# Hand-loaded activation tables and a new order of the weight splits in a two-block macaron transformer kernel

## The diff under test

The activation table set is loaded by an instruction at the head of each stage (and twice a chunk in the second attention); a hand-written load takes away all automatic ones. In the dense feed-forward ScalarE writes the high part of the next gate/up tile right behind the GELU, ahead of the down tile, and GpSimd writes the low part of the next gate/up tile ahead of that of the down tile. The loading order on SyncE is unchanged.

```diff
 # feed_forward, GpSimd
                     with pool.Fori(0, pairs - 1) as h:
                         for b in range(2):
+                            gu_low_part(first + h + 1, b)
                             dn_low_part(first + h, b)
-                            gu_low_part(first + h + 1, b)
 # feed_forward, ScalarE
+                nc.scalar.preload_act_table(func)
...
-                def values(n, b):
+                def values(n, b, more=True):
                     act.wait_ge(gu_done[b], n + 1)
                     act.wait_ge(prod_done[b], n)
                     nc.scalar.activation(acted[b][:], gate[b], func).then_inc(acted_done[b], 1)
+                    if more:
+                        gu_high_part(n + 1, b)
                     dn_high_part(n, b)
                     act.wait_ge(prod_done[b], n + 1)
                     nc.scalar.activation(h_high[b][:], prod[b][:], ACT.Copy).then_inc(h_high_done[b], 1)
...
                         for b in range(2):
                             values(first + h, b)
-                            gu_high_part(first + h + 1, b)
                     for b in range(2):
-                        values(last, b)
+                        values(last, b, more=False)
 # head of ScalarE's part in dequantise, layernorm, experts, route and attention
+                nc.scalar.preload_act_table(ACT.Exp)     # dequantise and attention
+                nc.scalar.preload_act_table(ACT.Sqrt)    # layernorm
+                nc.scalar.preload_act_table(ACT.Silu)    # experts
+                nc.scalar.preload_act_table(ACT.Tanh)    # route
 # second attention, in each chunk
+                        nc.scalar.preload_act_table(ACT.Sqrt)
                         act.wait_ge(sums_done, c + 1)
...
+                        nc.scalar.preload_act_table(ACT.Exp)
                         in_high_part(c, 0, 0)
```

## What the kernel has to compute

```python
x = x + 0.5 * ffn0(layernorm(x))     # tanh-GELU gate * up, then down; 2048 wide; weights unpacked from 4-bit codes
x = x + attn0(layernorm(x))          # grouped-query, causal, 16 heads of 128
x = x + 0.5 * ffn0(layernorm(x))     # the same weights again
x = x + 0.5 * ffn1(layernorm(x))     # 32 experts of width 176, top 6, and a shared one of 352; SiLU
x = x + attn1(layernorm(x))          # RMS-normed q and k, mixed channel shifts, 16 sequence shifts
x = x + 0.5 * ffn1(layernorm(x))

gelu  = jnp.tanh(0.7978845608028654 * (gate + 0.044715 * gate ** 3)) * gate * 0.5 + gate * 0.5
inter = gelu * up
out   = jnp.einsum('tn,hn->th', inter, Wd)
```

## The kernel as it stood

| what | value |
|---|---|
| measured, median of 3 | 3283.75 us |
| the profiled execution's own time | 3281.14 us |
| its span | 3279.3 us |
| TensorE (PE) busy | 2751.8 us, 84% |
| VectorE (DVE) busy | 2139.0 us, 65% |
| ScalarE (ACT) busy | 2008.4 us, 61% |
| GpSimd (POOL) busy | 1164.8 us, 36% |
| table loads at L698 (experts) | 125, 160.4 us in all, 1283 ns each |
| table loads at L491 and L481 (dense feed-forward) | 56 and 8, 71.8 and 10.3 us |
| TensorE in the stretch 206 to 1300 us | busy 982.91 of 1094 us, granted clock 0.97 |

### One profiled run, no edit

One profiled execution on the slowest core, in us unless ns is written; L12 is line 12 of the kernel. 1 busy time (PEld: TensorE's weight loads), 2 busy tenths in 40 slices (PEclk: granted clock), 3 DMA queues, 4 the chain that ended last, 5 costly groups with the idle time before them and its releaser, 6 DMA issues. The chain is left out here.

```text
span 3279.3 us, 51583 instructions
## 1 busy us (share of the span) xinstructions
PE 2751.8 (84%) x13056; PEld 2165.7 (66%) x13056; DVE 2139.0 (65%) x2937; ACT 2008.4 (61%) x3911; POOL 1164.8 (36%) x977
## 2 busy tenths in 40 slices
PE   0599979889887999488888879989899894888887
PEld 0477757777775777266666657768687672666665
DVE  9433358678673333588888747657475665888887
ACT  2366647667674665277777556666666552777775
POOL 5344412222233444155555331211313111555554
PEclk9899989999998999699999989999999996999999
DMA  5133211011011332144433220111112000434333
GB/s 161 56 92 92 86 34 37 27 32 34 26 35 56 91 91 69 30 120 123 123 119 121 74 69 26 52 38 35 54 32 63 27 22 27 123 119 122 121 122 113
DMA packets 177671, 237.40 MB, mean 72 GB/s; under 512 B 21405, under 2 KB 111645, under 8 KB 177181
## 3 DMA queue, kind: packets, MB, share of 16 engines
q1 hardware_dynamic: 175456, 230.64, 23.6%
q10 hardware_dynamic: 2176, 6.29, 0.5%
HBM read 227.91 MB, written 8.95 MB: 72 GB/s over the span
## 5 line engine op out<-in xcount | busy, mean ns | idle before, releaser
L615 POOL TENSOR_TENSOR acted_f<-acted_f,w_all_f 128x512 f32<-128x512 f32 x254 | 329.1, 1295 | 527.6 <-ACT acted_f L698 303.8
L735 DVE TENSOR_TENSOR gu_low_f<-gu_raw_f,gu_high_f 128x256 fp32r<-128x256 f32 x381 | 384.6, 1034 | 160.4 <-ACT gu_high_f L689 158.7
L1152 POOL TENSOR_TENSOR wi_low_a<-w_in_a,wi_high_a 128x256 fp32r<-128x256 f32 (+1 forms) x98 | 101.7, 1038 | 525.3 <-ACT wi_high_a L1391 525.3
L1422 ACT ACTIVATE probs_a<-probs_a,minus_peak_a 128x256 f32<-128x256 f32 (+1 forms) x512 | 239.2, 470 | 26.7 <-DVE minus_peak_a L1568 26.7
L1152 POOL TENSOR_TENSOR wo_low_a<-w_out_a,wo_high_a 128x256 fp32r<-128x256 f32 x128 | 120.7, 943 | 352.8 <-ACT wo_high_a L1396 352.8
L512 DVE TENSOR_TENSOR prod_f<-acted_f,banks 128x512 f32<-128x512 f32 x128 | 88.0, 688 | 227.7 <-ACT acted_f L491 227.7
L649 PE MATMUL bank<-h_high_f,dn_high_f 128*128 128x512 f32 x254 | 110.4, 435 | 119.4 <-DVE h_low_f L750 119.4
L640 PE MATMUL banks<-xn_low_f,gu_high_f 128*128 128x512 f32 x508 | 199.2, 392 | 0.0
L639 PE MATMUL banks<-xn_high_f,gu_high_f 128*128 128x512 f32 x508 | 198.9, 392 | 0.0
L641 PE MATMUL banks<-xn_high_f,gu_low_f 128*128 128x512 f32 x508 | 198.4, 391 | 0.0
L417 POOL TENSOR_TENSOR gu_low_f<-gu_raw_f,gu_high_f 128x512 fp32r<-128x512 f32 x128 | 171.7, 1343 | 73.2 <-ACT gu_high_f L481 73.2
(11 more groups left out here) (292 smaller groups left out, 8839.1 us busy)
## 6 DMA issues: line engine op xcount, KB each, us to landing
gu_raw_f<-in_ffn_gu SPq DMA_DIRECT2D x381, 128.0 KB, 2.0
gu_raw_f<-ffn_weights SPq DMA_DIRECT2D x128, 256.0 KB, 2.6
w_all_f<-combine_rows SPq DMA_DIRECT2D x127, 256.0 KB, 3.6
dn_raw_f<-in_ffn_down SPq DMA_DIRECT2D x127, 256.0 KB, 3.5
dn_raw_f<-ffn_weights SPq DMA_DIRECT2D x128, 128.0 KB, 2.0
w_out_a<-in_attn_o SPq DMA_DIRECT2D x128, 128.0 KB, 2.1
w_qk_a<-in_attn_qk SPq DMA_DIRECT2D x64, 256.0 KB, 2.6
w_in_a<-in_attn_q SPq DMA_DIRECT2D x66, 128.0 KB, 2.0
```

Source lines behind the costliest of these rows:

```text
L615: nc.gpsimd.tensor_tensor(acted[i][z].unsqueeze(1), acted[i][z].unsqueeze(1), w_all[z, bass.ds(n & 1, 1)], ALU.mult).then_inc(weighted[i], 1)
L735: nc.vector.tensor_tensor(gu_low[j][:], gu_raw[j][:], gu_high[j][:].bitcast(F32), ALU.subtract).then_inc(gu_split[j], 1)
L1152: nc.gpsimd.tensor_tensor(low, raw, high.bitcast(F32), ALU.subtract).then_inc(done, 1)
L1422: last = nc.scalar.activation(row, row, ACT.Exp, bias=minus_peak[b][:, i, s:s + 1], accum_out=total[b][:, i, s:s + 1])
```

## On the chip

New time over old: 1.0708, so slower.

The changed kernel takes 3519.76 us in the median of four runs (3516.19 to 3524.42), against 3284.27 us before. The ratio is 1.0708, 95% interval 1.0677 to 1.0739: slower by 235 us. The profiled execution took 3516.19 us, its span is 3514.4 us.

A forecast was written before the change was run, and what follows sets the result against it. The prediction took TensorE to bound the dense feed-forward at 4.08 us a tile, until the new order closes a ring of about 6.4. Sum: 3284 + 263 - 22 = 3525 us, range 3450 to 3575.

The forecast's parts named there:

- down low part: Dense feed-forward: GpSimd's write of the down tile's low part, put at 0.74 us of each tile's wait.
- gate/up low part: Dense feed-forward: GpSimd's write of the next gate/up tile's low part, put at 1.39 us of each tile's wait.
- This ring: Dense feed-forward: each tile waits for splits, down load and gate/up load in turn, about 6.4 us against 4.08.
- high part and handover: Dense feed-forward: ScalarE's gate/up high part at 0.62 us, then the handover at 0.07, in each tile's wait.
- from the down low part's end to the gate/up issue: Dense feed-forward, loading queue: put at 0.69 us, or 1.11 where the queue turns its loop.
- landing: Dense feed-forward: time for an issued gate/up load to land, put at 2.6 us of each tile's wait.
- 14 of 16: Dense feed-forward: tiles per chunk held to the longer period, in 8 chunks: 112 x 2.35 = 263 us more.
- What the tables bring: Whole kernel, 22 us off: 10 at dense feed-forward seams or stage heads, about 10 in experts, layernorms and attention a few.
- The reason for so little: Experts: behind the dropped 1.28 us load, ScalarE still waits 0.97 us for TensorE before the second SiLU.
- the rest of the turn: Experts: from the second SiLU on through third gate/up split, product and hidden split to TensorE; under 0.1 us returns.
- the seams of the dense feed-forward: Dense feed-forward: one table load of 1.28 us saved at each of 8 seams or stage heads, 10 us.
- the experts' return: Experts: 125 loads worth 160 us dropped, but less than 0.1 us a turn comes back, about 10 us in all.

## Afterwards

### Why the prediction was right

**The main cause.** The dense feed-forward used to run at 4.08 us a tile, set by TensorE. With the new orders the gate/up load of one buffer waits in the SyncE queue behind the down load of the other, that down load waits for the down low part, and GpSimd writes it behind the next gate/up low part, which needs the gate/up load before. This ring takes 6.7 us a tile. Shown: with both new orders and the hand-written tables kept, and only the gate/up loads issued a pair ahead of the down loads, the period went back to 4.08 us and the kernel took 3250.9 us in place of 3519.8. ScalarE's wait for these loads was 10.3 us before, 499.2 after, and 4.3 with the loads ahead.

**That a ring closes, and through which steps.** The forecast had each gate/up load wait in turn for the other buffer's high part, low part, down low part and down load. Right. The timeline after shows each step handing to the next, 6.60 us in one round. With GpSimd's order kept alone the kernel took 3486.3 us; with ScalarE's alone, 3388.6 us by a shorter ring of 5.3 us. Each of the two is a single run.

**Its length.** Forecast 6.4 us, measured 6.7. Two terms were mis-sized. The down low part was taken as 0.74 us, as in the kernel before, where it began ahead of VectorE's split of the hidden values. In its new place it begins behind that split and waits for it, and takes 1.19, so 0.45 more. The gate/up low part was taken as 1.39 us and counts 1.24, so 0.15 less, as it no longer begins behind that split. The other terms held within 0.2 us: high part and handover 0.71, from the down low part's end to the gate/up issue 0.69 or 1.11, landing 2.64 to 2.77. With ScalarE's order put back the down low part took 0.74 us again and a step 6.27.

**How many tiles are in it.** Forecast 14 of 16 in a chunk, and a cost of 263 us (a tile was put at 2.35 us more, where 6.4 less 4.08 is 2.32). Measured are 13 steps inside a chunk. In the mean of 8 chunks they take 86.9 us against 52.2 in the kernel with the hand-written table loads alone and both orders as before, 34.7 more; from chunk to chunk it is 32.6 us more, so about 2 us come back between chunks. Over the kernel with the tables alone the new orders cost 3519.8 - 3256.8 = 263 us. That this agrees to the microsecond is partly luck: the step is longer, there are fewer, and a part comes back.

**What the tables bring.** Forecast about 22 us, measured 28 us (3285.0 to 3256.8, tables alone). In the experts the forecast of less than 0.1 us a turn was too small. The reason for so little was right: behind the removed load ScalarE waited for TensorE, and that wait grew from 0.97 to 2.19 us, by nearly the load's 1.28. But a turn fell from 7.54 to 7.41 us on average (in neighbouring turns of the first expert stage from 7.61 and 7.44 to a steady 7.37), about 17 us in 127 turns, not 10. The forecast took the rest of the turn as fixed. On it lies VectorE's split of the hidden values, whose mean fell from 1144 to 1020 ns. A turn less this split is 6.34 us on average before, 6.33 after and 6.35 with the tables alone (119 turns each), so nearly all that a turn gained is in this split. It ends 0.55 us behind GpSimd's down low part, and this part now begins 0.81 us ahead of it, where it was 0.58 and 0.76. The stretches ahead of the experts brought less than the 10 us forecast for the seams of the dense feed-forward: all that lies ahead of the first expert turn was 7.0 us shorter with the tables alone.

**The total.** 3525 us forecast, 3519.8 measured. The misses are the ring's period (too short), its steps (too many), the experts' return (too small) and that of the dense feed-forward's loads (too large), and they cancel in part.

### What to carry to other kernels

The loads of this queue are issued in program order, so a wait in it holds back every later load. When consumers are reordered, write down the order in which buffers come free and give the queue the same order; otherwise a transfer that was hidden joins the path of each tile. To judge a reordering, follow one buffer's release through the queue to the next use and add the durations: if the sum for one tile is over the bound engine's time, the kernel slows by the difference, here (6.7 - 4.08) us a tile. A table load in a loop is worth what the turn's other path leaves, here 0.12 of 1.28 us.

### What the runs showed of the hardware

A split on GpSimd and one on VectorE do not share their time when they overlap: the one that began first keeps its length, and the other ends a fixed time behind it. VectorE's 128x512 split of the hidden values takes 0.69 us alone. Begun while a part on GpSimd runs, it ends about 0.55 us behind that part's end (0.54 to 0.56 us in 112 cases in the dense feed-forward before, 0.55 in the median of 121 in the experts), and the 128x256 down low part on GpSimd stays at its 0.74 us. The other way round the down low part takes 1.19 us and ends 0.61 us behind VectorE's split, and with GpSimd's order put back the 128x512 gate/up low part took 1.72 us and ended 1.13 behind it, against 1.27 alone. VectorE's product of gate and up, with one input in PSUM, costs nothing: in 16 cases the down low part ran beside it and kept 0.74 us. The Trainium skill, page "SBUF — State Buffer", section "SBUF: two separate sides", says that GpSimd and a VectorE operation with two inputs in SBUF share one pair of ports as an exclusive lock: the one that starts first has it for its whole instruction, and the other waits. The rows agree.

A table load took 1283 ns in each of the 214 cases before, 189 of them in the dense feed-forward and the experts. The Trainium skill, page "ScalarE: Activation LUTs", section "What ACT_TABLE_LOAD costs", gives about 1283 ns for the load, which agrees, and a drain of about 1380 ns more for a switch of sets. No such pause is seen. The rows below are of the kernel before, the first three in the expert loop, where the same set is loaded anew, the last three in a layernorm behind the first attention, where the set changes from the exponential's to the square root's:

```profile
1454.86 0.63 ACT L706 ACTIVATE h_tail_f<-prod_f 48x512 fp32r<-48x512 f32 x1 [0.93 <-DVE prod_f L745]
1455.50 1.28 ACT L698 ACT_TABLE_LOAD   x1
1456.80 0.60 ACT L698 ACTIVATE acted_f<-bank 128x512 f32<-128x512 f32 x1
...
991.81 1.06 ACT L302 ACTIVATE square_f<-centred_f 128x1024 f32<-128x1024 f32 x1 [0.66 <-DVE centred_f L326]
992.88 1.28 ACT L306 ACT_TABLE_LOAD   x1
994.18 0.26 ACT L306 ACTIVATE root_f<-banks,eps 128x4 f32<-128x4 f32 x1
```

In both the load begins within 0.02 us of the end of the operation before it, and the next operation as soon behind it. The page and the rows differ here on the drain, and the rows decide: a switch cost 1.28 us.

TensorE's granted clock fell too. Two stretches of the first dense feed-forward, before and then after, with the length, the busy time and count of TensorE, its weight loads, VectorE, ScalarE and GpSimd, then the granted clock, the DMA share and GB/s:

```profile
134.00:410.00 276.00, 263.50 (x1143) 214.97 (x1144) 98.14 (x133) 173.01 (x286) 132.67 (x127) 0.99 0.31 90
```

```profile
134.00:547.00 413.00, 313.87 (x1160) 235.61 (x1160) 109.53 (x137) 126.89 (x257) 151.67 (x128) 0.91 0.21 60
```

Between 253.79 and 256.35 us the matmuls followed at 0.43 us, the 1.2 GHz level, and then at 0.23, the 2.4 GHz level; just before that TensorE had waited 2.35 us for the gate/up low part. In two tiles of that stretch TensorE still waits 0.85 and 2.13 us for the gate/up low part, so the slower matmuls fit into the ring's slack. That the clock is not a second cause shows with GpSimd's order put back: there the mean granted clock was 0.954, against 0.956 in the kernel before and 0.941 in the changed kernel, and the kernel still lost 132 us against the one with tables alone, whose clock was 0.953.
